# A graph network: search items at every 4th edge, an eighth sorted window, 440 early tiles

## The edit

Items begin at a multiple of 4 edges; the host lays out, for each such beginning, the next 128 sources and destinations as one row of 1 KB, and one indirect read fetches an item for each of 128 partitions (before: eight reads of 128 bytes each). The plan of items is made by the same code, with the smaller slack. Eight windows are sorted instead of seven, 440 tiles instead of 320 are ranked beside the counting, in a round of four tiles every third lot of items instead of every fourth. In the last stage the low digit of the source and the place of the destination come from one subtraction of (first node of the block, first node of the window), whose result is read as bf16 by TensorE; the five one-hots of a unit are made by one operation on f16 places that stand there twice; and the two halves of a chunk's digits have as many tiles each as the chunk needs.

```diff
-RUN = 16
+RUN = 4
...
-SORTED = 7
+SORTED = 8
...
-EARLY = 320
+EARLY = 440
...
-EARLY_LOT, ROUND_EVERY = 40, 4
+EARLY_LOT, ROUND_EVERY = 40, 3
...
-FILLS, FILLS_A_TURN = -(-BUCKET_ROW[SORTED] * RECORD // P // KEYS_A), 8
+FILL_WORDS = KEYS_A // RECORD * RECORD
+FILLS, FILLS_A_TURN = -(-BUCKET_ROW[SORTED] * RECORD // P // FILL_WORDS), 8
...
-        stage = onehot_cols(0, STAGES * 2 * P).bitcast(I32).rearrange("p (s r n) -> p s r n", s=STAGES, n=2 * RUN)
+        stage = onehot_cols(0, STAGES * 2 * P).bitcast(I32).rearrange("p (s h e) -> p s h e", s=STAGES, h=2)
...
-        lo_i, hi_i = (onehot_cols(TEMP + n * 2 * P, 2 * P).bitcast(I32).rearrange("p (s r n) -> p s r n", s=2, n=RUN) for n in range(2))
-        lo_f, key_f = (onehot_cols(TEMP + (2 + n) * 2 * P, 2 * P).rearrange("p (s r n) -> p s r n", s=2, n=RUN) for n in range(2))
+        lo_i, hi_i = (onehot_cols(TEMP + n * 2 * P, 2 * P).bitcast(I32).rearrange("p (s e) -> p s e", s=2) for n in range(2))
+        lo_f, key_f = (onehot_cols(TEMP + (2 + n) * 2 * P, 2 * P).rearrange("p (s e) -> p s e", s=2) for n in range(2))
...
-        run_idx = spare[:, RUN_AT:RUN_AT + 2 * RUNS_PER_ITEM * CHUNKS].bitcast(I32).rearrange("p (c j) -> p c j", j=RUNS_PER_ITEM)
-        iota_run = sb("iota_run", [P, RUNS_PER_ITEM])
+        run_idx = spare[:, RUN_AT:RUN_AT + 2 * CHUNKS].bitcast(I32)
...
-        c_lo_i = rows16_f[:, AT:AT + 2 * CHUNK_TILES].bitcast(I32).rearrange("p (s k) -> p s k", s=2)
-        c_dst = rows16_f[:, AT + 2 * CHUNK_TILES:AT + 4 * CHUNK_TILES].rearrange("p (s k) -> p s k", s=2)
-        c_lo = rows16_f[:, AT + 4 * CHUNK_TILES:AT + 5 * CHUNK_TILES].bitcast(F16).rearrange("p (s k) -> p s k", s=2)
+        c_places = rows16_f[:, AT:AT + 4 * CHUNK_TILES].rearrange("p (s k e) -> p s k e", s=2, e=2)
+        c_lo = rows16_f[:, AT:AT + 4 * CHUNK_TILES].bitcast(BF16).rearrange("p (s k e) -> p s k e", s=2, e=4)[:, :, :, 1]
...
-        ident16_e = rows16_f[:, AT + 6 * CHUNK_TILES:AT + 6 * CHUNK_TILES + P // 2].bitcast(F16)
+        ident16_e = rows16_f[:, AT + 6 * CHUNK_TILES:AT + 6 * CHUNK_TILES + P // 2].bitcast(BF16)
...
+        g_place = dst_key[:, FIRST_UNIT * UNIT:TILES].bitcast(F16).rearrange("p (t e) -> p t e", e=2)
+        first_nodes = tmp_row[:, CHUNK_TILES * WIN + 256:CHUNK_TILES * WIN + 256 + 2 * BLOCKS].rearrange("p (b e) -> p b e", e=2)
+        assert len(BASES) <= 256
...
-                for g in range(EARLY_TAKES):
-                    if EARLY_TAKE_TURN[g] == n:
-                        take_early(g)
...
+                for g in range(EARLY_TAKES):
+                    if EARLY_TAKE_TURN[g] == n:
+                        take_early(g)
...
                     pool.wait_ge(s_unpack, c - STAGES + 1)
-                for j in range(RUNS_PER_ITEM):
-                    G.indirect_dma_start(out=stage[:, c % STAGES, j, :], out_offset=None, in_=edge_runs[:, :],
-                                         in_offset=bass.IndirectOffsetOnAxis(ap=run_idx[:, c, j:j + 1], axis=0)).then_inc(s_stage[c % STAGES], 16)
+                G.indirect_dma_start(out=stage[:, c % STAGES, :, :].rearrange("p h e -> p (h e)"), out_offset=None, in_=item_edges_at[:, :],
+                                     in_offset=bass.IndirectOffsetOnAxis(ap=run_idx[:, c:c + 1], axis=0)).then_inc(s_stage[c % STAGES], 16)
             near_rows(0)
...
                 link(V.tensor_tensor(first_col[:, a:b], first_col[:, a:b], near_col[:, a:b], ALU.add))
-                runs = near[:, c, 0:RUNS_PER_ITEM]
-                link(V.tensor_tensor(runs, over_cells(first_col, a, b, RUNS_PER_ITEM),
-                                     iota_run[:, :].rearrange("p (o j) -> p o j", o=1).to_broadcast([P, b - a, RUNS_PER_ITEM]), ALU.add))
-                V.tensor_scalar(run_idx[:, a:b, :], runs, float(PAD_ROW), None, ALU.min).then_inc(s_find, 1)
+                V.tensor_scalar(run_idx[:, a:b], first_col[:, a:b], float(PAD_ROW), None, ALU.min).then_inc(s_find, 1)
             def unpack(c):
                 s = c % 2
-                dve.wait_ge(s_stage[c % STAGES], 16 * RUNS_PER_ITEM * (c // STAGES + 1))
+                dve.wait_ge(s_stage[c % STAGES], 16 * (c // STAGES + 1))
                 if c >= 2:
                     dve.wait_ge(s_turned, c - 1)
-                edges_src, edges_dst = stage[:, c % STAGES, :, 0:RUN], stage[:, c % STAGES, :, RUN:2 * RUN]
+                edges_src, edges_dst = stage[:, c % STAGES, 0, :], stage[:, c % STAGES, 1, :]
                 V.tensor_scalar(lo_i[:, s], edges_src, P - 1, None, ALU.bitwise_and)
...
                     ints = recs[:, j % REC_RING, 0:tiles, :].bitcast(I32)
-                    link(V.tensor_scalar(c_lo_i[:, s, 0:tiles], ints[:, :, EDIM], P - 1, None, ALU.bitwise_and))
+                    if c.begins and c.w:
+                        link(V.memset(first_nodes[:, :, 1], float(c.w * WIN)))
                     if j >= 2:
                         dve.wait_ge(s_lo, 2 * j - 2)
-                    V.tensor_copy(c_lo[:, s, 0:tiles], c_lo_i[:, s, 0:tiles])
-                    V.tensor_scalar(c_dst[:, s, 0:tiles], ints[:, :, EDIM + 1], -float(c.w * WIN), None, ALU.add).then_inc(s_prep, 1)
+                        dve.wait_ge(s_chot, j - 1)
+                    b, n = c.blocks[0], len(c.blocks)
+                    V.tensor_tensor(c_places[:, s, 0:tiles, :].rearrange("p (b k) e -> p b k e", k=c.tiles),
+                                    ints[:, :, EDIM:EDIM + 2].rearrange("p (b k) e -> p b k e", k=c.tiles),
+                                    first_nodes[:, b:b + n, :].rearrange("p b (o e) -> p b o e", o=1).to_broadcast([P, n, c.tiles, 2]),
+                                    ALU.subtract).then_inc(s_prep, 1)
                 def src_hot(j):
...
                         dve.wait_ge(s_cmsg, j - 1)
-                    V.tensor_scalar(c_src[:, j % 2, 0, :], lo_ps, iota_p[:, 0:1], None, ALU.is_equal).then_inc(s_src, 1)
+                    cells = len(CHUNKS_S[j].blocks) * CHUNKS_S[j].tiles // 2 * P
+                    V.tensor_scalar(c_src[:, j % 2, 0, 0:cells], lo_ps[:, 0:cells], iota_p[:, 0:1], None, ALU.is_equal).then_inc(s_src, 1)
                 def add_rows(n):
...
                         dve.wait_ge(s_gused, n - HOT_RING + 1)
-                    for k in range(UNIT):
-                        t = (FIRST_UNIT + n) * UNIT + k
-                        last = V.tensor_scalar(g_hot[:, n % HOT_RING, k, :], iota_win[:, 0:UNIT_NODES], dst_key[:, t:t + 1], None, ALU.is_equal)
-                    last.then_inc(s_ghot, 1)
+                    V.tensor_tensor(g_hot[:, n % HOT_RING, :, :].rearrange("p k (j e) -> p k j e", e=2),
+                                    iota_win[:, 0:UNIT_NODES].rearrange("p (o j e) -> p o j e", o=1, e=2).to_broadcast([P, UNIT, UNIT_NODES // 2, 2]),
+                                    g_place[:, n * UNIT:(n + 1) * UNIT, :].rearrange("p n (o e) -> p n o e", o=1).to_broadcast([P, UNIT, UNIT_NODES // 2, 2]),
+                                    ALU.is_equal).then_inc(s_ghot, 1)
                 def unit_low(n):
...
-                        last = V.tensor_scalar(c_hot[:, s, k, :], iota_win[:, :], c_dst[:, s, k:k + 1], None, ALU.is_equal)
+                        last = V.tensor_scalar(c_hot[:, s, k, :], iota_win[:, :], c_places[:, s, k, 1:2], None, ALU.is_equal)
...
+                link(V.tensor_copy(g_place[:, :, 0], dst_key[:, FIRST_UNIT * UNIT:TILES]))
+                link(V.tensor_copy(g_place[:, :, 1], g_place[:, :, 0]))
+                link(V.tensor_scalar(first_nodes[:, :, 0], iota_win[:, 0:BLOCKS], float(P), None, ALU.mult))
+                link(V.memset(first_nodes[:, :, 1], 0.0))
...
                             pe.wait_ge(s_far, 2 * j - 1)
-                    for k in range(half * CHUNK_TILES // 2, min((half + 1) * CHUNK_TILES // 2, tiles)):
-                        at = k % (CHUNK_TILES // 2) * P
+                    for k in range(half * (tiles // 2), (half + 1) * (tiles // 2)):
+                        at = k % (tiles // 2) * P
                         last = M(lo_ps[:, at:at + P], c_lo[:, j % 2, k:k + 1].to_broadcast([P, P]), ident16_e, start=True, stop=True)
...
+    ends = [np.pad(np.asarray(a), (0, P), constant_values=-1) for a in (src, dst)]
+    begins = np.arange(RUNS + 1)[:, None] * RUN + np.arange(P)[None, :]
...
-        "edge_runs": np.pad(np.stack([np.asarray(src).reshape(RUNS, RUN), np.asarray(dst).reshape(RUNS, RUN)], axis=1).reshape(RUNS, 2 * RUN),
-                            ((0, 1), (0, 0)), constant_values=-1),
+        "item_edges_at": np.concatenate([a[begins] for a in ends], axis=1),
```

More of the change, by code:

```diff
@@ L414 @@
 CHUNKS_S = plan_chunks()
+assert all(len(c.blocks) * c.tiles % 2 == 0 for c in CHUNKS_S)
 STEPS = max(GATHERS, len(CHUNKS_S))
@@ L462, with gnn_kernel @@
 ROW_RING, REC_RING, ATTR_RING, HOT_RING = 6, 4, 4, 4
-def gnn_kernel(nc, x, src, dst, dst_rows, edge_runs, edge_recs, attr, w_l0, b_l0, w_edge, b_edge, w1, b1, gamma, beta,
```

(17 more changed lines are left out.)

## What the kernel has to compute

```python
dst = jnp.minimum((12500 * uniform((400000,)) ** 2.0).astype(int32), 99999)
_o = jnp.argsort(dst, stable=True); src = src[_o]; dst = dst[_o]

def _graph_conv(x, src, dst, out_norm, in_norm, W, b):
    h = x * out_norm[:, None]
    agg = segment_sum(h[src], dst, num_segments=N_NODES)
    agg = agg * in_norm[:, None]
    return agg @ W + b

def _L1_gnn_ref(x, edge_index, edge_attr, ...):
    ea = edge_attr @ W_edge.T + b_edge
    msg = relu(x[src] + ea)
    agg = segment_sum(msg, dst, num_segments=x.shape[0])
    h = (x + agg) @ W1.T + b1
    h = relu(gamma * (h - mean(h)) * rsqrt(var(h) + BN_EPS) + beta)
    return h @ W2.T + b2

x = layernorm(x + three graph_convs with elu)
x = layernorm(x + _L1_gnn_ref(x, ...))
```

## Where the time went without the edit

| what | value |
|---|---|
| time, median of 3 | 5517.15 us (5515.8 to 5519.86) |
| the profiled execution | 5517.41 us, span 5515.5 us |
| busy share of the span | PE 91%, DVE 79%, POOL 72%, ACT 43% |
| mean granted TensorE clock | 0.984 of full speed |
| reads of item edges, line 1167 | 472 transfers, 663.7 us busy on POOL |
| early records put, line 1209 | 320 transfers, 475.0 us busy on POOL |
| ranked records put, line 1264 | 1280 transfers, 1236.5 us busy on POOL |
| rows gathered, line 1299 | 1465 transfers, 1416.7 us busy on POOL |

### Its profile

The page is one execution under the profiler, slowest core; times in us unless marked ns, Lnnn a source line. Parts: engine busy times, 40 slices in busy tenths (PEclk is TensorE's granted clock), DMA queues, the critical chain, the costliest instruction groups (busy, mean ns, idle before and its releaser), DMA issues.

```text
span 5515.5 us, 115543 instructions
## 1 busy us (share of the span) xinstructions
PE 5016.6 (91%) x41545; PEld 3092.8 (56%) x41546; DVE 4375.9 (79%) x14463; ACT 2369.5 (43%) x4260; POOL 3994.8 (72%) x3849
## 2 busy tenths in 40 slices
PE   7999999999878999999999999888888888887887
PEld 5566666667665555555555544455555555554555
DVE  8899988889897656666556632599999999988997
ACT  4888788887742000000000111244444444444444
POOL 6578877778861777777777777777777777777772
PEclk9999999999998999999999999999999999999997
DMA  5533344433323788888998988522222222222221
GB/s 216 192 128 125 110 151 143 152 135 133 114 81 134 275 283 288 265 289 279 275 280 269 286 296 294 177 47 46 47 45 46 43 45 45 44 44 44 45 46 38
DMA packets 463902, 826.70 MB, mean 150 GB/s; under 512 B 187235, under 2 KB 296049, under 8 KB 456625
## 3 DMA queue, kind: packets, MB, share of 16 engines
q1 hardware_dynamic: 330814, 718.16, 38.3%
q0 software_dynamic: 117952, 75.42, 7.0%
q10 hardware_dynamic: 14562, 25.66, 1.7%
HBM read 616.70 MB, written 202.14 MB: 148 GB/s over the span
## 4 chain that ended last, share of the span: by engine, by line
PE 47%; DVE 26%; POOL 13%; issue 8%; ACT 5%; DMA 1%; POOLq 0%; DVEq 0%; SPq 0%; ACTq 0%
PE banks L2574 22%; DVE tmp L1993 7%; PE banks L2486 7%; POOL rows_f L1299 5%; POOL sorted_recs L1264 5%; PE banks L2449 5%; ACT wide L2211 3%; DVE onehot L1980 3%; PE banks L2735 2%; DVE rows_f L2000 2%; DVE rows_f L1965 2%; PE banks L2456 2%; DVE rows_f L1972 2%; POOL sorted_recs L1209 2%; DVE rows_f L1639 2%
## 5 line engine op out<-in xcount | busy, mean ns | idle before, releaser
L1299 POOL DMA_INDIRECT rows_f<-table,src_key x1465 | 1416.7, 967 | 463.9 <-issue 439.4
L1264 POOL DMA_INDIRECT sorted_recs<-onehot,rows x1280 | 1236.5, 966 | 471.0 <-issue 379.2
L2211 ACT ACTIVATE wide<-banks 128x784 fp8e4<-128x784 f32 x1563 | 1208.4, 826 | 317.2 <-PE banks L2486 312.2
L2574 PE MATMUL banks<-wide,rows_f 128*128 128x512 fp8e4 (+1 forms) x4900 | 1120.0, 375 | 9.8 <-DMA wide<-counts 9.6
L1167 POOL DMA_INDIRECT onehot<-edge_runs_dram,rows_f x472 | 663.7, 1406 | 270.7 <-issue 135.4
L2449 PE MATMUL banks<-wide,onehot 128*128 128x392 fp8e4 x3125 | 783.8, 331 | 0.3 <-ACT wide L2211 0.3
L1993 DVE TENSOR_SCALAR tmp<-iota_win,rows 128x512 f16<-128x512 f16 x2450 | 750.7, 376 | 0.0
L2486 PE MATMUL banks<-rows_f 128*128 128x196 f16 (+2 forms) x5011 | 672.6, 257 | 81.9 <-DVE rows_f L1644 44.9
L2486 PEld LDWEIGHTS banks<-rows_f 128*128 128x128 f16 x5011 | 479.5, 152 | 318.3 <-ACT wide L2211 220.5
L2574 PEld LDWEIGHTS banks<-wide,rows_f 128*128 128x128 f16 x4900 | 441.0, 98 | 386.9 <-issue 9.2
L2735 PE MATMUL banks<-tmp,rows_f 128*128 128x512 f16 x2450 | 591.3, 382 | 14.6 <-DVE rows_f L2000 14.6
(11 more groups left out here) (384 smaller groups left out, 8352.7 us busy)
## 6 DMA issues: line engine op xcount, KB each, us to landing
wide<-counts SPq DMA_DIRECT2D x504, 896.0 KB
counts<-wide SPq DMA_DIRECT2D x49, 3136.0 KB
rows_f<-table,src_key POOLq DMA_INDIRECT x1465
sorted_recs<-rows SPq DMA_DIRECT2D x34, 640.0 KB
sorted_recs<-onehot,rows POOLq DMA_INDIRECT x1280
rows_f<-sorted_recs SPq DMA_DIRECT2D x193, 72.0 KB
agg_a<-attr_dram ACTq DMA_DIRECT2D x50, 250.0 KB
agg_b<-attr_dram ACTq DMA_DIRECT2D x50, 250.0 KB
```

The costliest lines, as they stand in the source:

```text
L1264: G.indirect_dma_start(out=sorted_recs[:, :], out_offset=bass.IndirectOffsetOnAxis(ap=keys_of(t, t + 1).bitcast(I32), axis=0), in_=taken[g ...
L1299: G.indirect_dma_start(out=g_rows[:, n % ROW_RING, k, :], out_offset=None, in_=table32[:, :], in_offset=bass.IndirectOffsetOnAxis(ap=src_k ...
L2211: A.activation(win_counts[o.half % 2][:, :, d0:d0 + o.quads * QUAD].rearrange("p b (q c) -> p b q c", c=QUAD), counted, ACT.Copy, scale=UN ...
L2574: last = M(acc_d[m % 2].rearrange("p (h d) -> p h d", h=2)[:, 0:h, :], layer_rows[n][:, block, :], pieces[:, PLACE[k], 0:h, c * HALF:(c + ...
```

## Measured

Faster: a run takes 0.61% less time than it did.

The kernel takes 5484.62 us (median of 4, 5480.56 to 5490.31) against 5518.5 us for the kernel before in the same rounds: ratio 0.9939, 95% interval 0.9923 to 0.9954. That is 34 us faster, where 180 us were forecast. The execution shown here took 5486.8 us, with a span of 5485.0 us.

A forecast was written before the change was run, and what follows sets the result against it. It took VectorE, GpSimd and TensorE together to bound the message stage, and ScalarE to cap the counting's gain. 5517 less 105 (messages) and 75 (counting), dense layers unchanged, gave 5337 us, range 5255 to 5420.

The forecast's parts named there:

- the message stage, of which 105 us were expected: Message stage: VectorE, GpSimd and TensorE meet near 1720 to 1800 us of today's 1870, taken as 105 us saved.
- VectorE falls some 200 us, GpSimd 140 us, TensorE rises some 75 us, and all three meet near 1720 to 1800 us: Message stage: net change of each engine's busy time, with the stage's new time where the three come out level.
- 105, 130 and 40 us saved, 100 us added: Message stage, VectorE: merged unit one-hots 105, merged small operations 130, 22 fewer units 40; 25 more chunks add 100.
- 235 were taken: Message stage, VectorE: merged one-hots over 271 units, 105 us, and three small operations a chunk made one, about 130 us.
- the 60 us that were taken: Message stage, VectorE, eighth window: 25 chunks of 8 tiles add 100 us, 22 units that go save 40 us.
- 0.19 us for each of the small operations: Message stage, VectorE: price of each of three small operations a chunk that become one, about 130 us saved.
- 0.21 us for each one-hot of a unit: Message stage, VectorE: price of each of five one-hots that become one operation of 0.65 us, 105 us saved.
- The eighth window, priced at 100 us of VectorE and TensorE against 140 us of gathers: Message stage: 25 more chunks cost VectorE 100 us, TensorE about as much; 110 fewer gathers save GpSimd about 140 us.
- 75 us forecast: Counting: fewer items, one item read for eight and more early rounds, with ScalarE capping the gain; 75 us saved.
- 70 us of VectorE: Counting: about 900 of 7525 items go, each 128 low-digit cells at 0.077 us of VectorE, 70 us saved.
- 30 to 45 us for 30 more early rounds: Counting: 30 more early rounds cost about 1 to 1.5 us each.
- a saving of matmul cost and of GpSimd transfers that had no price: Counting: fewer items save some fixed matmul cost, and fewer GpSimd transfers run beside VectorE; no size given.

## Looking back

### Why the prediction was wrong

The forecast was 5337 us, 180 us faster; the kernel became 34 us faster (5484.62 against 5518.5 us). The direction was right. The main cause of the small gain is that the message stage, of which 105 us were expected, did not get shorter: 1901.8 us before, 1907.2 us after. The change took a load off the gathers and off VectorE, but added 25 steps to a loop in which TensorE waits until its operation comes up in the queue of VectorE, and the three came out even. Two choices, eight windows or seven and VectorE's lighter or older message work, give four kernels (first to last bucket one-hot, us; item reads and early tiles differ among them too, but act ahead of that stage):

| | older VectorE work | lighter VectorE work |
|---|---|---|
| seven windows | 1901.8 (kernel before) | 1907.6 |
| eight windows | 1978.5 | 1907.2 (kernel after) |

1. "VectorE falls some 200 us, GpSimd 140 us, TensorE rises some 75 us, and all three meet near 1720 to 1800 us" is the step that failed. It took each engine's sum of busy times for its limit, and TensorE's idle 13% for room. From the first to the last bucket one-hot of the kernel after, VectorE is busy 1688.74 us and TensorE 1689.65, yet the stage takes 1907 us, so neither meets its limit. The steps are a round trip: TensorE waits for a VectorE addition (123.3 us in all between 3600 and 5300 us) that stands behind another operation in VectorE's queue, and that operation waits for TensorE. With only the order of these two changed, no work added or removed, the stage fell from 1907.2 to 1823.8 us and the kernel to 5397.95 us. The gathers were not what that addition waited for: VectorE waited 5.4 us for their rows in the kernel after. In the kernel before, the same wait of TensorE was 201.2 us; what the reorder would give there was not run. On the idle share the Trainium skill, Perfetto Trace Analysis, Identifying the Most-Contended Engine, says that matmul busy share is not a good measure of how close TensorE is to its roofline. No run here measures that; what the runs show is that the idle share was no room that added work could simply fill, and that part of it came free only with the other order, in which TensorE is busy 847.65 of 900 us (3600 to 4500 us) instead of 798.38.

2. VectorE's savings were real, but smaller than forecast and mostly beside the path. The forecast's own terms add up to 175 us and not 200 (105, 130 and 40 us saved, 100 us added), and VectorE's busy time in the stage fell by 101 us (1790.19 to 1688.74). With the older VectorE work put back into the kernel after, it is 1851.15 us, so the lighter work saved 162 us where 235 were taken, and the eighth window cost the 60 us that were taken. The prices were durations, 0.19 us for each of the small operations and 0.21 us for each one-hot of a unit; but neighbouring operations overlap, and start to start the change saved 0.30 us a chunk and 0.30 us a unit, where 0.38 and 0.39 were taken. Of this saving again less than half came out as time: with the older work the kernel took 68 us longer (5552.52 us). A step with a unit is then paced by VectorE; with the lighter work the round trip takes over just beneath, at 5.61 us instead of 5.71 for the median step of eight tiles with a unit.

3. The eighth window, priced at 100 us of VectorE and TensorE against 140 us of gathers, costs 76.7 us of the stage with the older VectorE work (1901.8 to 1978.5) and nothing with the lighter work (1907.6 and 1907.2), because with seven windows the gathers are a limit of their own: with the lighter work 1465 of them at 1.30 us took 1903 us, and in the kernel before they ran at 1.28 us from 3535.4 to 5414.9 us with only 24 us of waits for VectorE. So two limits stood side by side: each half of the change relieves one and leaves or lengthens the other. Clearly below went only the reordered kernels: 1823.8 us with eight windows, and 1877.8 us with seven, where gathers and their issue are 96.8% of the chain and follow each other at 1.28 us.

4. The counting was mis-sized: 75 us forecast, 44.8 measured (some 48 as the mean of three kernels with the same counting). The terms with a price came to 25 to 40 us (70 us of VectorE less 30 to 45 us for 30 more early rounds); the rest of the 75 stood on a saving of matmul cost and of GpSimd transfers that had no price. The number of items fell as forecast, by 863 of 7525, and the one-hots of their low digits took 522 us of VectorE instead of 592, 70 us less as forecast. But what an item costs TensorE is mostly its columns: in the kernel after a product of 392 columns occupies 0.285 us and two of 196 columns 0.293 us, and all count products together keep TensorE busy 1016.1 us where it was 1016.5. Up to the first dense product VectorE's busy time fell by 57 us and TensorE's by only 10 (1573.49 to 1563.15 us). The early rounds cost less than forecast, about 10 us for 30 instead of 30 to 45. Fewer GpSimd transfers beside VectorE gave nothing that shows: the 2048-cell one-hot took 1225 ns where it took 1236, though GpSimd's item reads fell from 663.7 to 66.4 us. Whether ScalarE's 30 us of waits for attribute reads cost some of the rest stays open; reading them a little less often moved the kernel by 8 us, hardly more than the spread.

5. The dense products, forecast as unchanged, took 3.7 us more, 0.2%: right.

### What to carry to other kernels

Where several engines are 85 to 96% busy in one loop, do not add up each engine's work and take the largest sum as the new time: follow one step through the queues, from one product of TensorE to the next, and see which operations of another engine stand between and what is ahead of them in that engine's queue. Here one line moved was worth 87 us, and 161 us of work removed was worth 68. Price an operation that is to go by the time from its start to the start of the next one, not by its duration. And a change that shifts work from one full engine to another should be tested in halves, since two limits at the same height hide each other.

### What the runs showed of the hardware that was not expected

The time of a gather depends on what VectorE does beside it. The same indirect read has a median of 944 to 945 ns in all kernels, but its mean rose from 967 ns before to 987 ns after, and to 996 ns with seven windows and the lighter VectorE work. A few long gathers make the difference: in the kernel after, from 3600 to 5300 us, 114 of 1227 took more than 1.1 us, and they hold 51.6 of the 54.1 us by which all of them exceed the median. Sorted by what VectorE was doing when they began, 118 that began beside a unit's 1120-cell one-hot took 1.25 us on average, 585 that began beside a 512-cell one-hot 0.96, and 60 that began beside the addition from PSUM 0.94. (Sorting by overlap would mislead, since a long gather meets more operations.) Three of the longest, 3.13 us each, began beside a unit's one-hot and ended 0.12 to 0.13 us after the last of the bucket one-hots that followed it without a pause, ten operations later. The Trainium skill, SBUF — State Buffer, SBUF: two separate sides, in its box on VectorE blocking DMA, describes GpSimd as kept from writing descriptors while VectorE holds the port pair that they share. The ends of these gathers agree with it; which of the neighbouring operations holds a gather back, these traces can't tell apart. The other way round nothing showed: with GpSimd busy 774.92 us instead of 1204.99 in the first 1600 us, VectorE's 2048-cell one-hot took 1225 ns instead of 1236.
